# Cross-attention and routed feed-forward on one core: the count product between two tiles' weighted values, the vector engine's drains and table steps in another order

### What is the reference?

```
xn  = layernorm(x)
x1  = x + tanh(g_xattn) * (softmax(Q K^T / 4) V Wo + bo)     16 heads of 16; Q from xn, K and V from the context
xn2 = layernorm(x1)
p   = softmax(xn2 Wg);  top 2 of 8 experts, weights normed to 1
out = x1 + tanh(g_ffn) * sum over the two experts of weight * (square(relu(xn2 W1[e])) W2[e])
```

### Which lines change?

It puts the same instructions in another order; none is added or removed.

- PE: `weighted_values(v, i)` does one tile. The count product stands between the first tile's and the second's; before, it stood behind both, the next unit's max product and the score's short product. The block product stands ahead of the max product of its slot.
- DVE: a round's drain of the count product (`place`, `ends`, `count`) stands ahead of the division. `xn2lo` stands ahead of `both` and of the first norm's statistics. In the count's slots from round 4 on, `open` and `opened` now come ahead of the logits' reduction.
- DVE: the first table's steps (`table_steps(s, 0)`) are spread over the slots 46, 48, 50, 52 and 54 and stand ahead of the division there; `taken`, `expert_at`, `row_at` of slot 55 stand ahead of the max reduction. The second table stays where it was.
- ACT: `topT` is written ahead of `qhi` in the slots that have both.

```diff
-TABLE_LAG = [[0, 1, 2, 9, 10, 11], [0, 1, 2, 3, 4, 5]]
+TABLE_LAG = [[2, 4, 6, 8, 10, 10, 11], [0, 0, 1, 2, 3, 4, 5]]
+BLOCK = 6
...
+                v = top_half(s)
+                if v is not None:
+                    act.wait_ge(t_top, v + 1)
+                    act.wait_ge(t_score, v)
+                    act.activation(topT[:, :], shared_place["top", v][:, 0:GT * P], ACT.Copy, scale=-1.0).then_inc(a_top, 1)
                 g = q_group(s)
...
+                u, v, r = max_unit(s), pv_half(s), count_group(s)
+                if v is not None and q_group(s) is None:
+                    weighted_values(v, 0)
+                    if r is not None:
+                        count_product(r)
+                    weighted_values(v, 1)
+                elif r is not None:
+                    count_product(r)
+                if u is not None:
+                    max_product(u)
...
+                if table_at(s, 0) == ph:
...
+                if table_at(s, 1) == ph:
...
+                if table_at(s, 2) == ph:
+                    link(dve.tensor_tensor(own_order[:, :, :], order[:, :].rearrange("p (c q) -> p c q", q=P),
+                                           ident.unsqueeze(1).broadcast_to([P, BC, P]), ALU.mult))
+                    link(dve.tensor_reduce(order_at[:, :], own_order[:, :, :], AX.X, ALU.add))
...
                 u1, v = max_unit(s), pv_half(s)
+                while ("count", count_group(s)) in plan:
+                    route_one()
                 if v is not None and q_group(s) is None:
+                    table_steps(s, 0)
                     attn_step(v)
...
+                if table_at(s, BLOCK) == 0:
+                    block_rows(0)
                 if u1 is not None and u1 % GT == 0:
                     max_step(u1)
                 if v is not None and q_group(s) is not None:
+                    table_steps(s, 0)
                     attn_step(v)
```

More of the change, by code:

```diff
@@ L858, in _ @@
                     ins.then_inc(a_q, 1)
-                v = top_half(s)
-                if v is not None:
-                    act.wait_ge(t_top, v + 1)
-                    act.wait_ge(t_score, v)
-                    act.activation(topT[:, :], shared_place["top", v][:, 0:GT * P], ACT.Copy, scale=-1.0).then_inc(a_top, 1)
                 g = norm2_apply(s)
@@ L1173, in _ @@
-                if vs is not None:
-                    for i, (k, q) in enumerate(passes):
-                        mm = pe.matmul(bank[4][:, 0:GT * P], k[:, MAIN:KW], q, start=(i == 0), stop=(i == 3))
-                    mm.then_inc(t_score, 1)
-                r = count_group(s)
-                if r is not None:
+                    if i == 0:
+                        pe.wait_ge(a_exp, v + 1)
+                        pe.wait_ge(v_attn, v)
+                        if v % (2 * GPB) == 0:
+                            pe.wait_ge(v_vals, 2 * (b + 1))
+                            pe.wait_ge(v_ones, 1)
@@ new lines, in weighted_values @@
+                    dst = bank[5][:, i * UH * VW:(i + 1) * UH * VW]
+                    for n in range(CHUNKS):
+                        pe.matmul(dst, probT[v % 2][:, n, i * P:(i + 1) * P],
+                                  v_long[b % 2][:, c, n * UH * VW:(n + 1) * UH * VW], start=(n == 0), stop=False)
+                    mm = pe.matmul(dst, probT[v % 2][:, CHUNKS, i * P:(i + 1) * P], v_short[b % 2][:, c, :],
+                                   start=False, stop=True)
+                    if i == GT - 1:
+                        mm.then_inc(t_pv, 1)
@@ L1211, in _ @@
                     mm.then_inc(t_block, 1)
+                u, v, r = max_unit(s), pv_half(s), count_group(s)
[8 more added lines that the diff above has]
+                    max_product(u)
+                if v is not None and q_group(s) is not None:
+                    weighted_values(v, 0)
+                    weighted_values(v, 1)
+                if nv is not None and s <= 0:
+                    value_product(nv)
+                if s == BIAS:
+                    take_shared()
+                    pe.wait_ge(v_bvw, 1)
+                    pe.wait_ge(d_wo, 32)
+                    for d in range(DC):
+                        mm = pe.matmul(shared_place["bias", 0][:, 0:D], bv_wide[:, d, :], wo_sb[:, d, :],
+                                       start=(d == 0), stop=(d == DC - 1))
+                    mm.then_inc(t_bo, 1)
+                if vs is not None:
+                    for i, (k, q) in enumerate(passes):
+                        mm = pe.matmul(bank[4][:, 0:GT * P], k[:, MAIN:KW], q, start=(i == 0), stop=(i == 3))
+                    mm.then_inc(t_score, 1)
                 g = logit_group(s)
@@ L1367, in ffn, with block_rows @@
                     sum_rows(sum_at[j])
+            def block_rows(ph):
+                n = STARTS[ph + 1] - STARTS[ph]
+                src = shared_place["block", ph]
+                dve.wait_ge(t_block, ph + 1)
+                if ph == 0:
+                    dve.tensor_scalar(taken[:, :], src[:, 2 * P:2 * P + NB], -float(2 ** 20), None, ALU.mult).then_inc(v_taken, 1)
+                js = slice(STARTS[ph], STARTS[ph + 1])
+                dve.tensor_copy(expert_at[:, js], src[0:1, P:P + n]).then_inc(v_places, 1)
+                dve.wait_ge(v_places, ph + 1)
+                dve.scalar_tensor_tensor(out=row_at[:, js], in0=expert_at[:, js], scalar=AREA / EW,
+                                         in1=src[0:1, 0:n], op0=ALU.mult, op1=ALU.add).then_inc(v_rows, 1)
@@ L1608, in _ @@
-                ph = table_at(s, 1)
-                if ph is not None:
-                    link(dve.tensor_tensor(own_order[:, :, :], order[:, :].rearrange("p (c q) -> p c q", q=P),
-                                           ident.unsqueeze(1).broadcast_to([P, BC, P]), ALU.mult))
-                    link(dve.tensor_reduce(order_at[:, :], own_order[:, :, :], AX.X, ALU.add))
-                ph = table_at(s, 2)
-                if ph is not None:
-                    link(dve.tensor_tensor(ahead[:, :, :], order[:, :].unsqueeze(1).broadcast_to([P, BC, NB]),
-                                           order_at[:, :].unsqueeze(2).broadcast_to([P, BC, NB]), ALU.is_gt))
```

136 lines of the change are left out of this document (49 added, 87 removed).

### What did one profiled run look like?

The page is one execution under the profiler, slowest core; times in us unless marked ns, Lnnn a source line. Parts: engine busy times, 40 slices in busy tenths (PEclk is TensorE's granted clock), DMA queues, the critical chain, the costliest instruction groups (busy, mean ns, idle before and its releaser), DMA issues.

```text
span 545.3 us, 13392 instructions
## 1 busy us (share of the span) xinstructions
PE 506.5 (93%) x4133; PEld 459.9 (84%) x4133; DVE 379.2 (70%) x971; ACT 280.2 (51%) x564; POOL 244.4 (45%) x346
## 2 busy tenths in 40 slices
PE   5799999999989889888898999999999999999991
PEld 3589898988988879877787988999999999999981
DVE  5556676786778778898877887555545766777662
ACT  3346465654546444564564555555555555555540
POOL 5065434677667736564533432000004545565342
PEclk9799999999999999999999999999999999999996
DMA  7201312433433252254552648422225666777543
GB/s 231 91 2 59 99 58 80 126 117 125 132 103 106 88 186 91 76 175 155 153 169 88 203 156 270 127 89 78 78 78 146 187 201 198 218 231 228 173 134 118
DMA packets 63874, 73.93 MB, mean 136 GB/s; under 512 B 8128, under 2 KB 56512, under 8 KB 63808
## 3 DMA queue, kind: packets, MB, share of 16 engines
q1 hardware_dynamic: 56560, 55.45, 32.3%
q0 software_dynamic: 6272, 16.79, 10.5%
q10 hardware_dynamic: 976, 0.84, 0.5%
HBM read 42.78 MB, written 32.37 MB: 138 GB/s over the span
## 4 chain that ended last, share of the span: by engine, by line
PE 78%; DVE 11%; issue 5%; ACT 2%; DMA 1%; POOL 1%; another core or an unknown queue 0%; POOLq 0%; SPq 0%; DVEq 0%; ACTq 0%
PE pair L953 43%; PE pair L1150 10%; PE pair L1038 6%; PE pair L989 5%; PE pair L1001 3%; PE pair L1175 2%; PE pair L1152 2%; PE pair L1069 2%; DVE top L1417 1%; PE pair L1105 1%; PE pair L1059 1%; DVE xn2lo L1516 1%; DVE small L1511 1%; DVE attn L1430 1%; DVE small L1426 1%
## 5 line engine op out<-in xcount | busy, mean ns | idle before, releaser
L721 POOL DMA_INDIRECT ys<-y_scratch,list_at x64 | 64.9, 1014 | 137.9 <-ACT hThi L811 92.3
L706 POOL DMA_INDIRECT xe_scratch<-stage,list_at x64 | 65.1, 1018 | 46.4 <-ACT hrelu L827 9.9
L953 PE MATMUL pair<-w2hi,hThi 128*128 x284 | 80.0, 282 | 1.9 <-ACT y_sb L804 0.9
L953 PE MATMUL pair<-w2lo,hThi 128*128 x284 | 80.2, 282 | 0.0
L953 PE MATMUL pair<-w2hi,hTlo 128*128 x284 | 79.4, 280 | 0.0
L1349 DVE TENSOR_TENSOR hTlo<-pair,hThi 128x512 fp32r<-128x512 f32 x71 | 49.0, 691 | 41.1 <-ACT hThi L811 30.6
L1150 PE MATMUL pair<-long,probT 128*128 128x136 f32 x512 | 72.3, 284 | 1.3 <-ACT probT L890 1.3
L1365 DVE TENSOR_TENSOR hsq<-pair,hrelu 128x512 f32<-128x512 f32 x71 | 49.0, 690 | 34.7 <-ACT hrelu L827 31.6
L827 ACT ACTIVATE hrelu<-pair 128x512 f32<-128x512 f32 x71 | 42.6, 600 | 50.1 <-PE pair L953 42.6
L1150 PEld LDWEIGHTS pair<-long,probT 128*128 128x128 f32 x512 | 63.9, 190 | 3.7 <-ACT probT L890 2.7
L953 PE MATMUL pair<-w1hi,xgThi 128*128 x142 | 62.2, 438 | 0.0
(11 more groups left out here) (191 smaller groups left out, 1270.5 us busy)
## 6 DMA issues: line engine op xcount, KB each, us to landing
xg<-xe_scratch SPq DMA_DIRECT2D x71, 128.0 KB
y_scratch<-y_sb SPq DMA_DIRECT2D x71, 128.0 KB
raw<-in_L_ffn_W SPq DMA_DIRECT2D x16, 512.0 KB
xs<-in_x SPq DMA_DIRECT2D x16, 256.0 KB, 3.0
x_scratch<-xs SPq DMA_DIRECT2D x16, 256.0 KB, 2.4
xn_scratch<-xn SPq DMA_DIRECT2D x16, 256.0 KB
stage<-xn_scratch SPq DMA_DIRECT2D x32, 128.0 KB
x1s<-x_scratch SPq DMA_DIRECT2D x32, 128.0 KB
```

The costliest lines, as they stand in the source:

```text
L706: pool.indirect_dma_start(xe_dram[:, :], bass.IndirectOffsetOnAxis(ap=list_at[:, k, t:t + 1], axis=0), stage[i][:, :], None).then_inc(d_xe ...
L721: pool.indirect_dma_start(ys[t % YB][:, k, :].bitcast(I32), None, y_dram[:, :], bass.IndirectOffsetOnAxis(ap=list_at[:, k, t:t + 1], axis= ...
L953: mm = pe.matmul(dst, l(k), r(k), start=(k == 0 and i == 0), stop=(k == n - 1 and i == 2))
```

### How fast was the old version?

| | |
|---|---|
| median of three runs | 545.95 us (545.81 to 546.42) |
| the profiled execution | 547.13 us, of which the span of the page is 545.3 us |
| PE busy | 506.5 us, 93% |
| PE weight loads (PEld) | 459.9 us, 84% |
| DVE busy | 379.2 us, 70% |
| ACT, POOL busy | 280.2 us, 244.4 us |
| mean granted TensorE clock | 0.986 of 2.4 GHz |

### What was expected?

PE was taken as the bound, with 78% of the chain. Terms 4.2 + 1.8 - 1.1 - 0.2 - 0.3 = 4.4 us, rounded to 4.3, took the median from 545.95 to 541.6 us; range 537.0 to 545.6.

### What happened to the run time?

New time over old: 0.9885, so faster.

The changed kernel took **539.57 us** (median of 4 runs, 539.35 to 540.11), the kernel before beside it 545.88 (545.5 to 546.42): a ratio of 0.9885, 95% interval 0.9868 to 0.9902, so 6.3 us less. The profiled execution took 539.4 with a span of 537.6, against 547.13 and 545.3.

What follows compares the result with a forecast made beforehand.

Steps and rivals of the forecast that it cites:

- The count's drain: Six count slots: PE's 6.7 us of waits go, less the count product's new wait for `attnTlo`; 4.2 us gained.
- rival 2: The table's steps are held by POOL's additions, as `ahead` was: only 2.6 us gained, 543.3 us; chance 0.06.
- Rival 3: All six count slots: PE waits for `attnTlo` as long as for the count; no change, 545.9 us; chance 0.10.
- `xn2lo`, worth 0 in the count slots: Six count slots: `top`'s wait for `xn2lo` goes, but `attnTlo` still limits the count product; 0 gained.
- Slot 45: `xn2lo` no longer behind five table steps of slot 44, so PE's 2.05 us wait goes; 1.8 us gained.
- Round 2: Count's wait in this round: `attnTlo` ends before the second tile's old start, so nothing is lost; 1.07 us gained.
- the table steps of slot 48: `open` and `order`, 0.84 us, ahead of the division in slot 48, with no logits behind; 0 lost.
- Slot 50: Round 4: `open` and `opened` ahead of the logits, plus `own_order` and `order_at`, delay `xnT`; 1.1 us lost.
- Slots 52 and 54: Table steps ahead make `xnT` wait 1.15, while the q product's 1.9 us wait shortens about as much; 0.2 lost.
- The rest: `topT` ahead of `qhi`: a 0.8 us wait ends for 0 gain; later `qhi` and `qlo` delay `attnTlo`, 0.3 us lost.
- Rival 4: Slots 18, 26, 34, 42, 50, 54: logits 1.2 us later hold up `xnT`; 2 us slower, 547.9 us; chance 0.09.
- rival 1: DVE is not late: q product gains its 1.9 us, slot 50 loses nothing; about 8.5 gained, 537.5 us; chance 0.18.

Runs made afterwards that it cites:

- table back: Changed kernel with the first table's steps, its block product and `row_at` back in their old slots and places: 541.54 us beside 546.66 of the kernel before.
- count alone: Kernel before with only the count product between the two tiles and its drain ahead of the division: 543.25 us beside 546.66.
- `onehot` late: Changed kernel with `in_first` and `onehot` of slot 54 behind the logits' drain again: 541.09 us beside 546.01 of the kernel before.
- the first four experiments: Changed kernel with the count product, the first table's steps or `xn2lo` put back, and count alone: 541.16, 541.54, 540.81 and 543.25 us.
- low sooner: Changed kernel with `w1hi` of slot 17 behind `attnThi` and `topT` of slot 18, `w2lo` of slot 57 at slot 58's end: 540.72 us beside 546.01.
- three together: Changed kernel with low sooner, `onehot` late and the steps after the count's drains behind the logits' drain: 540.14 us beside 546.01.

### Why was the prediction right, step by step?

The forecast was 541.6, and 539.57 came. The prediction's sum was 4.4; the marks show 6.08, or 5.5 without the slots 59 to 61. The mechanism is the one that it named, and its signs are there, but for the q product's wait for `row_at`, 0.5 and not about 1. In part the sum came near by luck: the rounds 0 to 3, slot 45, the slots 52 to 54 and the rest gave 1.7 more than forecast, the rounds 4 and 5 gave 0.5 less, and the second took back part of the first.

- **The count's drain, 4.2 forecast.** Right, in mechanism and size. Alone it gave 0.36, 0.86, 1.11 and 0.97 in the first four rounds against 0.22, 0.77, 1.07 and 0.9, and 0.10 in round 5 for 0.10. In the changed kernel round 5 (slots 57 to 59) lost 0.23: `top` of slot 58 waits 1.23 for `xn2lo`, 1.00 before (rival 2, below). In round 4 what it gained was taken back by `xnT` of slot 51, as the prediction had it under slot 50. The new wait stands where it was put: 1.05 in round 0, then 0.52, 0.20, 0.52, 0.68, and 1.13 in round 5, 4.1 in all against the 3 to 6 named, longest in the rounds 0 and 5. Rival 3, the wait that only changes its name, holds for round 5 alone (and for most of round 0).
- **`xn2lo`, worth 0 in the count slots beside the count's drain.** Right in the main: putting it back cost 0.46 in all. With the count left behind, the rest of the change gained 1.4 in the rounds 1 to 3, and the waits for `xn2lo` went there. Here a part's value depends on which other part is there, and the sum of the parts alone would have been too large.
- **Slot 45, 1.8 forecast.** 2.02 came. The cause is the one named, the five table steps ahead of `xn2lo`: with them moved and `xn2lo` in its old place it is still 2.02, with `xn2lo` moved and the table back 0.84.
- **Round 2, mis-sized by 0.35.** 1.44 came for 1.07. The step that failed is "it stays where it was, since DVE does the same work ahead of it in another order": counted from the short exponential, `attnTlo` ended 2.13 after it before (152.10 to 154.23) and 1.80 after it now (150.19 to 151.99), and that 0.33 is the difference. In round 4 it went the other way, 2.28 instead of 1.92, behind the table steps of slot 48, which the prediction put at 0 (table back, above).
- **Slot 50, 1.1 forecast as lost by `xnT`.** It waits 1.03, and round 4 with slot 51 comes out at -0.17, forecast 0. The edit that put `open` and `opened` behind the logits gave back 0.80, so these two steps are the cause. The prediction had 0.65 of them and 0.45 of `own_order` and `order_at`; with the count alone the same wait is 1.02 without the latter two, so `open` and `opened` are enough for it. The mis-sized term is `open`: 0.75 and 0.95 in those two traces for the 0.42 taken, since POOL's addition runs beside it. With 0.75 in place of 0.42 the prediction's own sum, without the 0.45, gives 1.0:

```profile
217.28 1.30 POOL L775 TENSOR_TENSOR xs<-xs,bo_sb 128x512 f32<-128x512 f32 x1
...
218.12 0.75 DVE L1319 TENSOR_TENSOR open<-ends,cst 128x256 f32<-128x256 f32 x1
```

- **Slots 52 and 54, 0.2 lost forecast, 0.36 gained.** `xnT` waits 0.99 as forecast (1.15), but the q product's wait fell by 1.4 to 0.5, not to about 1. The step that failed is the row taken for `in_first`: its own time ahead of the division was right (0.42 for 0.45), but in the kernel before it took 1.27 beside POOL's addition (the earlier trace rows show the same for `ahead`), and this went as well. `onehot` late shows its price: 0.55 in that stretch.
- **The rest, 0.3 lost forecast.** Not seen. `topT`'s wait of 0.77 went, and the next max product waited 1.43 for 0.40 instead, so that nothing was gained, as said (the trace names no releaser); a loss by the later `qhi` shows in no round. No run has `topT`'s move alone.
- **Behind round 5**, 0.5 came between the slots 59 and 61 that no step had. It came in all of the first four experiments too (0.54 to 0.64), with the count split or not, so it is no single part's: it is put down to the profiled execution of before, by argument and not by a second trace of that kernel.

Rival 2 was right that steps run long beside POOL's addition, and wrong about which. `ahead` and `in_first` had been long in the kernel before (1.51 and 1.27) and left its way (0.68 and 0.45). `open` of slot 50 was long in both (0.65 before, 0.75 after), and so was the routing step `chosen` of slot 56, own length 0.18, with 1.00 and 1.23 of wait for `xn2lo` in slot 58; before, then after:

```profile
250.63 1.38 DVE L1283 TENSOR_TENSOR chosen<-chosen,cst 128x32 f32<-128x32 f32 x1
...
244.19 1.82 DVE L1291 TENSOR_TENSOR chosen<-chosen,cst 128x32 f32<-128x32 f32 x1
```

Rival 4 would have shown as waits of `xnT` in the slots 19, 27, 35 and 43; none is there. Of rival 1 one part came, most of the q product's 1.9; slot 50 lost its 1.03 all the same.

### What carries over to other kernels?

When a product is pulled ahead to hide its drain, it pulls its own condition ahead too: the gain is the old wait less the lateness of whatever frees its bank, and this can be worked out slot by slot from the rows before. Two edits that shorten the same slot were worth little more than the larger one here, so measure them apart and together. A wait that is removed in one slot may return as a longer one two slots on, as in low sooner, and the granted clock may fall behind it.

### What did the runs show of the hardware?

- **A VectorE step with both operands in SBUF, beside POOL's addition of two SBUF operands,** lasted until 0.05 to 1.1 us behind the end of the addition. In 54 of 56 such rows of the thirteen traces it ends its own length less 0.11 to 0.17 us behind it: `chosen` 0.05 to 0.07 (own 0.18), `share` 0.07 (0.20), `placed` 0.09 to 0.10 (0.22), `open` 0.28 to 0.30 (0.42), `in_first` 0.28 to 0.30 (0.45), `ahead` 0.55 (0.68), `w2lo` 1.09 to 1.10 (1.22). This holds whether the step is stamped up to 0.61 ahead of the addition or up to 0.97 behind its start; so `chosen` took 1.82 for 0.18, `share` 1.83, `in_first` 1.72, `ahead` 2.10, `w2lo` 2.98. It is as if the step did all its work after the addition, which took its usual 1.26 to 1.31. In the other two rows, `w2lo` of low sooner and of three together, stamped 0.77 and 0.82 ahead, `w2lo` took its own length and the addition 1.58 and 1.54:

```profile
261.63 1.21 DVE L1665 TENSOR_TENSOR w2lo<-raw,w2hi 128x1024 fp32r<-128x1024 f32 x1
...
262.40 1.58 POOL L775 TENSOR_TENSOR xs<-xs,bo_sb 128x512 f32<-128x512 f32 x1
```

  Steps with one operand in PSUM kept their length beside the addition (`xs<-pair,tg,xs` 0.75, `attn` 0.42). The Trainium skill, "SBUF — State Buffer", section "Who interferes with whom", says that a VectorE instruction with two SBUF inputs contends with a GpSimd instruction that reads SBUF, and that the order of issue decides which of the two blocks. The times agree with this, in both directions; the order of issue itself is not what the stamps show, as a step stamped 0.6 us ahead was still the one held.
- **TensorE's clock** fell to 0.50 (1.2 GHz) for some 3.4 us in four of the kernels, behind one wait of PE of 1.8 to 2.1 us or two of 0.86 and 0.85; in count alone it cost 1.5 us. The kernel before waited 2.05 at slot 45 and kept 1.00. A wait of this size is thus a risk here and no fixed price.
- **The start.** Between 17 and 26 us the clock stood at 0.50 for 3.4 to 6.8 us in every one of the thirteen profiles, and the first short exponential came between 28.3 and 30.3 us. That spread, 2 us, is larger than what most edits gave: gains of about 1 us were read from the marks, as the medians could not tell them.
